# Mixture-of-experts stage: tokens sorted by expert through device memory, six products of a token pair with one expert instead of eight

### Which function is being tuned?

```
x = x + linear_attention(layernorm(x))                  # layer 0
n = layernorm(x)
e = argmax(softmax(n @ Wg.T))                           # expert 0 or 1 of each token
out0 = gelu(n @ W0a.T + b0a) @ W0b.T + b0b              # 256 -> 512 -> 256
out1 = relu(n @ W1a.T + b1a) @ W1b.T + b1b
x = x + (out0 if e == 0 else out1)
# layer 1: attention whose scores are taken between feature channels, q.T k summed over all tokens,
# and whose output rows are mixed by Wo (rows of Wo belong to tokens of x in that sum)
x = x + attention(layernorm(x));  x = x + ternary_ffn(layernorm(x))
```

### Which lines change?

The mixture is worked on in six units of 256 tokens. The own pair (pair 0) still meets both experts, in its own order (units 0 and 1). The other 768 tokens are written to device memory sorted by expert: VectorE takes a gate value straight from the rows of x (the gate's vector made mean-free once, `gd`), `rk` counts on TensorE how many tokens of the same expert lie ahead, VectorE turns that into a slot (`sl`), GpSimd scatters the rows (`sc`, six indirect DMAs with the token's number and two masks behind each row), and three DMAs bring them back into `xe`. The rows of Wo follow their tokens (`gw`, six gathers). Of the sorted pairs the first goes through expert 0, the last through expert 1 (units 2 and 5); two more units, 3 and 4, take the expert and the pair from two values loaded into registers (`ld`), so that the pair in which the experts meet gets both. For these units first-layer weights are copied by ScalarE (`wd`), both activations are made and one is overwritten, and operands are addressed by registers. The own pair's norm and turn stand ahead, the norms of the other pairs behind the reload. Loads of v and of the own rows of Wo are issued ahead of k and q.

```diff
-HB = 4
+W = 2 * P
+RT = TB - OWN
+ROW = C + 3
+ID, MASK = C, C + 1
+UNITS = 6
+UNIT_PAIR = (0, 0, 1, None, None, 3)
+UNIT_EXPERT = (0, 1, 0, None, None, 1)
+CHOSEN = (3, 4)
 HEAT = (7, 4, 4, 4, 6, 4, 6, 4, 4, 4, 4, 4)
 XSLOTS = 3
...
 PE_ORDER = """
 heat.0 wc.wk heat.4 T.0.0 T.0.1 wc.wq K.0 T.0.2 T.0.3 K.1 q.0 ks.0 K.2 q.1 K.3 X.0 X.1 ks.1 ks.2 ks.3 X.2 X.3 q.2 OT.0
-vk q.3 M OT.1 pr.0 OT.2 pr.1 OT.3 pr.2 pr.3 T.1.0 T.1.1 H.0.0.0 H.0.1.0 H.0.0.1 H.0.1.1 H.0.2 H.0.3 H.1.0 Y.0.0 H.1.1
-H.1.2 H.1.3 T.1.2 T.1.3 Y.0.1 H.2.0 H.2.1 H.2.2 Y.1.0 ws fs H.2.3 H.3.0 Y.1.1 Y.2.0 H.3.1 H.3.2 H.3.3 vt.0 vt.1 Y.2.1
-Y.3.0 Y.3.1 G.0 G.1 RW.0 G.2 G.3 RW.1 kb.0 kb.1 kb.2 s.0 s.1 RW.2 t.0 RW.3 t.1 U.0 U.1 o.0 o.1 heat.1 heat.5 T.3.0
-T.3.1 heat.2 h3.0 h3.1 h3.2 h3.3 y3.0 y3.1 y3.2 y3.3
+vk q.3 M OT.1 pr.0 OT.2 pr.1 OT.3 pr.2 rk.1 pr.3 rk.2 T.1.0 H.0.0 fs H.0.1 rk.3 vt.0 H.1.0 vt.1 H.1.1 Y.0 Y.1 T.1.1
+H.2.0 H.2.1 T.1.2 ld H.3.0 H.3.1 Y.2 T.1.3 H.4.0 H.4.1 Y.3 H.5.0 H.5.1 Y.4 ws Y.5 G.0 RW.0 G.1 G.2 RW.1 G.3 kb.0 kb.1
+kb.2 s.0 s.1 RW.2 t.0 RW.3 t.1 U.0 U.1 o.0 o.1 heat.1 heat.5 T.3.0 T.3.1 heat.2 h3.0 h3.1 h3.2 h3.3 y3.0 y3.1 y3.2 y3.3
 """
 ACT_ORDER = """
 W.wk T.0.0 T.0.1 W.wq K.0 T.0.2 T.0.3 W.w0a q.0 K.1 R.0.0 R.0.1 q.1 K.2 K.3 R.0.2 R.0.3 pre.gelu.0 W.w0b W.w1a W.w1b
-xk q.2 OT.0 q.3 M fa.0 OT.1 OT.2 fa.1 fa.2 OT.3 N.1.0 N.1.1 T.1.0 T.1.1 H.0.0 H.0.1 H.0.2 H.0.3 H.1.0 fa.3 W.wo3 N.1.2
-N.1.3 T.1.2 T.1.3 H.1.1 H.1.2 H.1.3 W.wo0 W.k H.2.0 H.2.1 H.2.2 H.2.3 H.3.0 W.wo1 H.3.1 ws N.2.1 H.3.2 H.3.3 R.2.0
-pre.exp.1 R.2.1 vt.0 N.2.2 vt.1 R.2.2 W.wo2 N.2.3 R.2.3 evG sx s.0 s.1 pre.gelu.2 t.0 evR t.1 U.0 U.1 T.3.0 T.3.1 h3.0
-h3.1 h3.2 h3.3
+xk q.2 OT.0 q.3 M fa.0 OT.1 OT.2 fa.1 fa.2 OT.3 N.1.0 T.1.0 fa.3 H.0.0 vt.0 H.0.1 vt.1 H.1.0 H.1.1 W.wo0 ld wd.3.0
+wd.3.1 wd.4.0 wd.4.1 T.1.1 N.1.2 H.2.0 H.2.1 T.1.2 N.1.3 H.3.0 H.3.1 T.1.3 H.4.0 H.4.1 N.2.1 H.5.0 H.5.1 W.wo1 R.2.0
+R.2.1 ws W.wo2 W.k N.2.2 R.2.2 W.wo3 N.2.3 R.2.3 pre.exp.1 evG sx s.0 s.1 pre.gelu.2 t.0 evR t.1 U.0 U.1 T.3.0 T.3.1
+h3.0 h3.1 h3.2 h3.3
 """
 DVE_ORDER = """
 S.0.0 lW.wk T.0.0 cq T.0.1 lW.wq S.0.1 K.0 N.0.0 T.0.2 N.0.1 T.0.3 S.0.2 K.1 lR.0.0 S.0.3 N.0.2 N.0.3 K.2 K.3 lD.0
-lD.1 nd.0 lN.0 xk nd.1 vk lD.2 nd.2 M lD.3 nd.3 pr.0 S.1.0 pr.1 S.1.1 pr.2 pr.3 T.1.0 T.1.1 S.1.2 S.1.3 lW.w0b.0
-lW.w1a.1 lH.0.0 lH.0.1 lH.0.2 lH.0.3 mk.0 mb.0 mk.1 Y.0.0 mb.1 T.1.2 T.1.3 lH.1.0 lH.1.1 lH.1.2 lH.1.3 lH.2.0 lH.2.1
-Y.0.1 Y.1.0 mk.2 mb.2 S.2.0 fs lH.2.2 N.2.0 lH.2.3 Y.1.1 ft.0 S.2.1 mk.3 lH.3.0 Y.2.0 lH.3.1 lW.wo3 lH.3.2 lH.3.3 mb.3
-Y.2.1 Y.3.0 S.2.2 ft.1 Y.3.1 S.2.3 lR.2.2 lR.2.3 ft.2 evG ft.3 lsx kb.0 kb.1 kb.2 s.0 s.1 p.0 pb.0 p.1 ft.4 ft.5 evR
+lD.1 nd.0 lN.0 xk nd.1 vk lD.2 nd.2 gd M lD.3 nd.3 pr.0 S.1.0 pr.1 mk.1 pr.2 sl.1 mk.2 pr.3 sl.2 T.1.0 mk.3 sl.3
+lW.w1a.1 fs lH.0.0 lW.w0b.0 lH.0.1 lW.w0b.1 mk.0 lH.1.0 lH.1.1 mb.0 Y.0 Y.1 S.1.1 N.1.1 T.1.1 S.1.2 T.1.2 S.1.3 lH.2.0
+lH.2.1 ld lH.3.0 lH.3.1 mb.1 Y.2 T.1.3 mb.2 lH.4.0 lH.4.1 Y.3 S.2.0 S.2.1 N.2.0 mb.3 lH.5.0 lH.5.1 Y.4 S.2.2 Y.5 S.2.3
+lW.wo3 lR.2.2 lR.2.3 ft.0 ft.1 ft.2 evG ft.3 lsx kb.0 kb.1 kb.2 s.0 s.1 p.0 pb.0 p.1 ft.4 ft.5 evR
 pb.1 wb.0 wb.1 ft.6 o.0 S.3.0 o.1 S.3.1 N.3.0 N.3.1 T.3.0 T.3.1 ft.7 h3.0 h3.1 lg.0 lg.1 h3.2 h3.3 lg.2 lg.3 y3.3
 """
 POOL_ORDER = """
-S.0.0 S.0.1 B.0.1 S.0.2 lR.0.1 S.0.3 lW.w0a.1 lR.0.2 lR.0.3 B.0.2 bdiff B.0.0 B.0.3 lN.1 lN.2 lN.3 lW.w1b.0 S.1.0
-S.1.1 lW.w0a.0 lW.w1b.1 lW.w0b.1 lW.w1a.0 S.1.2 S.1.3 B.1.0 B.1.1 B.1.3 B.1.2 wf S.2.0 S.2.1 lW.wo0 lW.k.1 lR.2.1
+S.0.0 S.0.1 B.0.1 S.0.2 lR.0.1 S.0.3 lW.w0a.1 lR.0.2 lR.0.3 B.0.2 bdiff B.0.0 B.0.3 lN.1 lN.2 lN.3 lW.w0a.0 S.1.0
+lW.w1a.0 sc.1 sc.2 sc.3 lW.w1b.0 lW.w1b.1 B.1.0 S.1.1 gw.1 S.1.2 gw.2 S.1.3 gw.3 B.1.1 B.1.2 B.1.3 wf S.2.0 S.2.1
+lW.wo0 lW.k.1 lR.2.1
 lW.k.0 lR.2.0 S.2.2 B.2.0 S.2.3 lW.wo1 lW.wo2 S.3.0 S.3.1 B.3.0
 """
 
@@ -104,6 +111,8 @@
...
+        def expert_of(u, turn_):
+
+            return 1 - turn_[u - CHOSEN[0]]
+
+        def biases_of(u, f, turn_):
+
+            if u in CHOSEN:
+                return cols[:, bass.ds(expert_of(u, turn_) * FT + (P + f), 1)]
+            return parts[("b0a", "b1a")[UNIT_EXPERT[u]]][:, f:f + 1]
+
+        def chosen_turns(eng):
+
+            eng.wait_ge(slot_ready, PAIRS)
+            return tuple(eng.value_load(turns[0:1, i:i + 1], min_val=0, max_val=1) for i in range(2))
+
...
+        def choose_weights(eng, u, part, turn_):
+
+            eng.wait_ge(w_lo["w0a"], 2)
+            eng.wait_ge(w_lo["w1a"], 2)
+            src = (first_h, first_l)[part][:, bass.ds(expert_of(u, turn_), 1), :]
+            dst = (wd_h, wd_l)[part][u][:].rearrange("p (a n) -> p a n", a=1)
+            if eng is nc.scalar:
+                last = nc.scalar.activation(dst, f32(src), ACT.Copy)
+            else:
+                last = eng.tensor_copy(dst, f32(src))
+            last.then_inc(wd_ready[part], 1)
...
             sp.wait_ge(pr_filled, PAIRS)
-            sp.dma_start(raw["wo"][:], wo).then_inc(wo_in, 16)
-            for k, src in (("k", qk), ("q", qq), ("v", qv)):
+            load("v", qv)
+            sp.dma_start(raw["wo"][:, 0:OWN, :], wo[:, 0:OWN, :]).then_inc(wo_in[0], 16)
+            for k, src in (("k", qk), ("q", qq)):
                 load(k, src)
 
             sp.dma_start(bvr[:], bv[0].partition_broadcast(P)).then_inc(w_in["bv"], 16)
+            sp.wait_ge(scattered, 16 * RT)
+            for g in range(PAIRS - 1):
+                rows_g = sorted_rows[g * W:(g + 1) * W, :].rearrange("(p i) c -> p (i c)", i=2)
+                sp.dma_start(xe[:, 2 * g:2 * g + 2, :].rearrange("p i c -> p (i c)"), rows_g).then_inc(routed_in[g], 16)
...
+                elif kind == "sc":
+
+                    p, = at
+                    pool.wait_ge(tables_set, 3)
+                    pool.wait_ge(slot_ready, p)
+                    pool.wait_ge(mask_ready, earlier(("mk",), ("mk", p), DVE_PLAN) + 1)
+                    pool.wait_ge(x1_added, p + 1)
+                    for t in (2 * p - OWN, 2 * p - OWN + 1):
+                        nc.gpsimd.indirect_dma_start(sorted_rows, bass.IndirectOffsetOnAxis(ap=slot_of[:, t:t + 1], axis=0),
+                                                     xe[:, t, :], None).then_inc(scattered, 16)
+                elif kind == "gw":
+
+                    p, = at
+                    pool.wait_ge(pr_filled, PAIRS)
+                    pool.wait_ge(routed_in[p - 1], 16)
+                    for t in (2 * p, 2 * p + 1):
+                        nc.gpsimd.indirect_dma_start(
+                            raw["wo"][:, t, :], None, wo.rearrange("p t c -> (p t) c"),
+                            bass.IndirectOffsetOnAxis(ap=xe[:, t - OWN, ID:ID + 1].bitcast(I32), axis=0)).then_inc(wo_in[p], 16)
...
+                    u, h = at
+                    act.wait_ge(h_filled, 2 * u + h + 1)
+
+                    wait(act, y_filled, u - 1)
+                    if u in CHOSEN:
+                        act.wait_ge(x1_added, PAIRS)
+                        wait(act, h_lo[h], u)
+                        other = expert_of(u, act_turns)
+                    banks = {f: ps[:, 2 + 2 * (u % 2) + h, f % 2 * W:(f % 2 + 1) * W] for f in (2 * h, 2 * h + 1)}
+                    if u in CHOSEN:
+                        biases_ = {f: biases_of(u, f, act_turns) for f in banks}
+                        for f, bank in banks.items():
+                            last = nc.scalar.activation(hidden[:, f * W:(f + 1) * W], bank, ACT.Relu, bias=biases_[f])
+                        last.then_inc(h_relu, 1)
+                        act.wait_ge(h_relu, 2 * (u - CHOSEN[0]) + h + 1)
+                        for f, bank in banks.items():
+                            spare = FT * W + f % 2 * W - f * W
+                            last = nc.scalar.activation(hidden[:, bass.ds(other * spare + f * W, W)], bank, ACT.Gelu,
+                                                        bias=biases_[f])
+                    else:
+                        func = (ACT.Gelu, ACT.Relu)[UNIT_EXPERT[u]]
+                        for f, bank in banks.items():
+                            nc.scalar.activation(hh[u % 2][:, f, :], bank, func, bias=biases_of(u, f, None))
+                            last = nc.scalar.activation(bank, bank, func, bias=biases_of(u, f, None))
+                    last.then_inc(h_act, 1)
...
+                elif kind == "gd":
+
+                    dve.wait_ge(tables_set, 3)
+                    nc.vector.tensor_copy(behind[:], behind_i[:])
+                    dve.wait_ge(gate_diff, 1)
+                    link(nc.vector.reduce_sum(gate_mean[:], row["g0"], AX.X))
+                    link(nc.vector.tensor_scalar(gate_mean[:], gate_mean[:], 1.0 / C, None, ALU.mult))
+                    link(nc.vector.tensor_scalar(row["g0"], row["g0"], gate_mean[:, 0:1], None, ALU.subtract))
                 elif kind == "mk":
 
                     p, = at
-                    dve.wait_ge(gate_diff, 1)
-                    dve.wait_ge(xn_ready, norm(1, p) + 1)
+                    dve.wait_ge(x1_added, p + 1)
```

(151 more changed lines are left out.)

150 lines of the change are left out of this document (80 added, 70 removed).

### What did one profiled run look like?

How to read it: one execution, slowest core, us unless ns; L and a number is a source line. 1 busy time by engine, 2 the same in 40 slices (tenths; PEclk the granted TensorE clock), 3 DMA queues, 4 the chain that set the end, 5 groups by cost and what they waited for, 6 DMA issues and landing times.

```text
span 134.9 us, 2471 instructions; the slowest of 8 cores (133.7 to 134.9 us)
## 1 busy us (share of the span) xinstructions
PE 129.5 (96%) x835; PEld 116.6 (86%) x835; DVE 99.0 (73%) x246; ACT 77.4 (57%) x147; POOL 65.3 (48%) x74
## 2 busy tenths in 40 slices
PE   6989999999999999999999999999999999998991
PEld 4769999998887989898979989999898888986990
DVE  2039999799875979655399998668398689986672
ACT  0075999985696499579913649905811047502720
POOL 4001278898679991399902079198980000015000
PEclk9999999999999999999999999999999999999999
DMA  4999999920003979600000000000000000000002
GB/s 121 240 300 260 291 348 265 325 92 5 0 2 78 287 278 291 239 1 0 0 5 0 2 0 0 5 0 0 0 0 0 5 0 0 0 0 5 5 0 78
DMA packets 3037, 11.91 MB, mean 88 GB/s; under 512 B 336, under 2 KB 848, under 8 KB 2384
## 3 DMA queue, kind: packets, MB, share of 16 engines
q1 hardware_dynamic: 3024, 11.74, 28.8%
HBM read 11.48 MB, written 0.26 MB: 87 GB/s over the span
## 4 chain that ended last, share of the span: by engine, by line
PE 79%; DVE 8%; DMA 6%; issue 2%; POOL 1%; ACT 1%; DVEq 0%; SPq 0%; ACTq 0%; POOLq 0%
PE ps L923 63%; PE ps L914 10%; DMA x<-in_x 6%; PE ps L959 3%; DVE den L747 1%; PE ps L1004 1%; DVE den L750 1%; DVE qk L407 1%; POOL rstd L492 1%; PE ps L938 1%; DVE stats L691 1%; DVE Q L416 1%; PE ps L1181 1%; PE ps L1100 1%; DVE rden L751 1%
## 5 line engine op out<-in xcount | busy, mean ns | idle before, releaser
L492 POOL TENSOR_TENSOR rstd<-mv,mhalf 128x2 f32<-128x2 f32 (+1 forms) x14 | 10.0, 713 | 43.5 <-DVE mv L697 43.5
L594 ACT ACTIVATE hh<-ps,cols 128x512 fp32r<-128x512 f32 x16 | 11.3, 707 | 10.1 <-PE ps L923 10.1
L518 POOL TENSOR_TENSOR x<-x,rowc 128x512 f32<-128x512 f32 x10 | 12.9, 1300 | 7.4 <-ACT xn L382 4.8
L691 DVE BATCH_NORM_STATS2 stats<-x 128x6 f32<-128x256 f32 x26 | 9.8, 416 | 7.1 <-DMA x<-in_x 6.8
L359 DVE TENSOR_TENSOR hl<-ps,hh 128x512 fp32r<-128x512 f32 x16 | 10.9, 688 | 5.3 <-ACT ps L595 5.0
L382 ACT ACTIVATE xn<-x,shift,rstd 128x256 f32<-128x256 f32 x14 | 7.6, 594 | 5.8 <-POOL shift L500 5.8
L595 ACT ACTIVATE ps<-ps,cols 128x512 f32<-128x512 f32 x16 | 10.9, 681 | 0.0
L554 ACT ACTIVATE xTh<-ps 128x512 fp32r<-128x512 f32 (+1 forms) x10 | 5.2, 558 | 8.4 <-PE ps L959 8.4
L938 PE MATMUL ps<-ones 128*128 128x512 f32 x25 | 8.5, 484 | 1.3 <-DVE ones L669 1.3
L706 DVE TENSOR_TENSOR xTl<-ps,xTh 128x512 fp32r<-128x512 f32 (+1 forms) x10 | 6.2, 632 | 3.6 <-ACT xTh L554 3.6
L793 DVE SCALAR_TENSOR_TENSOR x<-ps,mask,x 128x256 f32<-128x256 f32 x16 | 7.0, 477 | 2.5 <-PE ps L923 2.4
(11 more groups left out here) (210 smaller groups left out, 416.9 us busy)
## 6 DMA issues: line engine op xcount, KB each, us to landing
...
```

The costliest lines, as they stand in the source:

```text
L492: nc.gpsimd.tensor_tensor(rstd[:, n % 4, 0:w], mv[:, n % 4, 0:w, 1], mhalf[:, 0:w], ALU.pow).then_inc(rstd_ready, 1)
L518: nc.gpsimd.tensor_tensor(xs, xs, bias.to_broadcast([P, 2, C]), ALU.add).then_inc(biased, 1)
L594: nc.scalar.activation(hh[e][:, f, :], bank, func, bias=bias)
L691: last = nc.vector.bn_stats(stats[:, n % 8, i, 0:6], x[:, t, :])
```

### How fast was the old version?

| | |
|---|---|
| time, median of 3 runs | 136.94 us (136.93 to 136.97) |
| span of the profiled execution, slowest core | 134.9 us (cores 133.7 to 134.9) |
| granted TensorE clock | 1.00 on seven cores, 0.996 on one |
| TensorE busy | 129.5 us, 96% of the span |
| VectorE busy | 99.0 us, 73% |
| ScalarE busy | 77.4 us, 57% |
| GpSimd busy | 65.3 us, 48% |
| DMA | 11.9 MB, its queue 28.8% of the 16 engines' span |
| chain that ended last | TensorE 79%, VectorE 8%, DMA 6% |

### What did the forecast say?

The prediction took TensorE to bound the mixture without a gap: -11.5 for matmuls left out, +1.0 +1.5 +1.5 +5.3 +2 +1.1 for additions, sum +0.9 us, so 137.9 us, range 132.8 to 142.5.

### Faster or slower?

The edit cost 29.2% of the run time.

The changed kernel takes 177.01 us (median of 4 runs, 176.81 to 177.43) against 136.95 us: 1.292 times the kernel before, 95% interval 1.290 to 1.294, so 40.1 us slower. The forecast was 137.9 us with a range up to 142.5. An execution can fall into a slower state in which the cores of a die show a lower granted clock, whatever the kernel: in the experiments one of the three runs with the fold of Wo cut (179.64 us) was in it and is left out, as are three of the six with the orders changed and the fold whole, and all runs of the kernel before at 140.40 us were in it, so that what was measured beside them carries no interval.

A forecast was written before the change was run, and what follows sets the result against it.

The forecast's parts named there:

- the premise on which its sum rests: Through the mixture the chain of waits lies on TensorE without a gap; fewer matmuls save time, every new wait adds it.
- two visits fewer save 11.5 us: In the mixture, leaving out two visits of a pair, each 5.76 us of TensorE matmuls, takes 11.5 us off.
- 5.3 us for the first sorted pair's norm: After unit 1's add, TensorE idles until the first sorted pair is normalised and turned: 5.3 us added, the largest term.
- The tail: The Gram matrix now ends right ahead of the product that reads it: 1.1 us added.
- The gate work ahead of the mixture: Before the first turn, the mean-free gate vector adds 1.0 us and gate values of two pairs add 1.5 us.
- The third pair's rank products and the wait for low weights: Rank products on TensorE and the wait for low weights behind them: 1.5 us added.
- The round trip: Scatter to device memory and reload should be hidden under units 0 and 1, with no time added.
- Register loads and register-addressed matmuls: On TensorE, register loads and slower issue of matmuls addressed by registers add 2 us, a guess.
- A lower clock after the long idle stretch: A risk named for times above the forecast: the clock drops after TensorE's long idle stretch; no size or own chance given.
- A scatter that outlasts units 0 and 1: A risk named for times above the forecast: the scatter is not hidden by these units; no size or own chance given.

### Why was the prediction wrong?

The forecast was 137.9 us; the kernel takes 177.0. The step that failed is the premise on which its sum rests: that in the mixture the chain of waits lies on TensorE without a gap, so that matmuls left out are time saved, and that sorting adds one new wait, 5.3 us ahead of the first sorted pair. What the runs showed instead follows.

**Main cause.** After the change TensorE no longer sets the pace: units 2 to 5 run as one serial chain of norm, turn (transposition and its high and low part), product, activation and low part over four engines, in orders of work that make nothing ahead for the next pair. TensorE's idle time went from 5.4 to 42.9 us. With the same work in other orders (the three sorted pairs normalised one after another as soon as they are back, their turns placed between products, GpSimd's bias additions made early, k and Wo rounded early) the kernel took 159.8 us, 1.169 (1.164 to 1.175) of the kernel before: orders alone are about 17 of the 40.1 us. ScalarE shows it in the changed kernel: unit 2's activations stood behind the next pair's norm until 74.5 us, and the next pair's turn, in PSUM at 75.6, behind the activations until 77.4. The 17 us are not all this chain: rounding k early alone gave 3.1 of them, and part is that the bias additions left VectorE's way (the next cause). What the order of norms and turns is worth by itself was not run.

**Second cause, GpSimd beside VectorE.** A cast of 128x512 from SBUF to SBUF took VectorE 5.88 us while GpSimd added biases and began to fold Wo (add up its tiles), and 0.43 us in the next unit, with GpSimd idle. TensorE waited 12.0 us for what stood behind it. With the fold cut to one column the wait was 4.8 us and the kernel took 169.3 and 170.5 us, about 7 less. The Trainium skill, page SBUF — State Buffer, section "Who interferes with whom", says that a VectorE instruction in a two-port mode, which a cast can enter, and a GpSimd one exclude each other for a whole instruction, the one that issues second being blocked, and that a VectorE operation with two SBUF inputs contends with a GpSimd one that reads SBUF. The trace agrees on who disturbs whom: the cast and the low parts with two SBUF inputs grew (2.71 us against 0.69), while in the kernel before low parts read from PSUM took 0.69 us beside the same fold (timelines of VectorE and GpSimd before):

```profile
61.46 0.69 DVE L359 TENSOR_TENSOR hl<-ps,hh 128x512 fp32r<-128x512 f32 x1 [0.22 <-ACT ps L595]
...
61.16 4.90 POOL L397 TENSOR_TENSOR scratch<-scratch,wo_raw 128x1024 f32<-128x1024 f32 x2
```

It shows a longer block than one instruction: the cast lasted through three additions of 1.18 us, and in the changed kernel through the first pass of the fold as well. The prediction priced the units whose expert is chosen at run time by their matmuls and did not see that their hidden rows now lie in SBUF, where VectorE's passes over them meet GpSimd.

**The step "two visits fewer save 11.5 us".** A visit is a pair of tiles meeting one expert. Its price, 5.76 us of matmuls at 0.12 us each, is right as TensorE work, and wrong as time. In the kernel before, with two visits left out, no sorting, and GpSimd's low parts of k and Wo moved ahead, the time fell by 1.4 us (135.28 beside 136.72, ratio 0.990, 0.988 to 0.992); without that move it was 137.9 beside 140.4 us, 2.5 less, without an interval. In the first of these the mixture took about 7.7 us less, and the next stage about 6.5 us more, since the Gram matrix waited 3.8 us for layer 1's rows and then ran at half clock for a stretch. The other engines' work, in the orders in which it was written, came just behind a TensorE that was busy for 96% of the span. With 1.4 to 2.5 us in place of the 11.5 the forecast's sum is +9.9 to +11.0 us instead of +0.9, an estimate; the rest of the 40.1 us is in the two causes above and in what stays open.

**The step "5.3 us for the first sorted pair's norm".** TensorE was to stand idle until that pair is normalised and turned. Right for the first pair: 5.6 us from the add of unit 1's result to unit 2's first product. It was counted once. The second and third sorted pair pay again, because their statistics, norms and turns stand behind the previous unit in three orders: 7.6 and 8.2 us from turn to turn on ScalarE, where a unit has 5.76 us of matmuls, and 12.0 us of waiting for the low part of the third.

**The tail, "1.1 us ahead of the product with k".** That wait is 0.6 us. But the stretch from the first Gram product to the first product with k went from 11.3 to 24.1 us: GpSimd's low parts of k waited for a rounding that ScalarE now makes late. Moving that one pass of 1.1 us early gave 173.9 us, 3.1 less. The order lists in the diff show the move; the prediction did not read them for ScalarE and GpSimd.

**Steps that held, and one that was short.** The gate work ahead of the mixture (the gate's vector and the gate values) was given 2.5 us, and that stretch grew by 2.8 with the first two rank products in it. The third pair's rank products and the wait for low weights were given 1.5 us, and the wait for w0b's low part alone is 2.7: VectorE's pass over it took 3.39 us beside GpSimd's low part of w1b, and 0.68 with the scatters left out. The round trip was said to hide behind units 0 and 1: without scatter and reload the kernel took 175.0 us, 2.0 less, and that wait of 2.7 us was gone. Register loads and register-addressed matmuls were given 2 us, a guess, and such matmuls start every 0.12 us like the others (timeline of TensorE, second product of unit 3):

```profile
105.86 0.28 PE L1092 MATMUL ps<-second_h,hh 128*128 x1
105.98 0.28 PE L1092 MATMUL ps<-second_l,hh 128*128 x1
106.10 0.28 PE L1092 MATMUL ps<-second_h,hh 128*128 x1
```

**The named risks.** A lower clock after the long idle stretch did come, 0.89 to 0.90 over the span, and it is a small part: with idle products in the waits it was 0.96 to 0.99 and the time 178.2 us. In that run the Gram matrix began its products with low rows about 2.2 us sooner after the mixture's start, and eight idle products on the path (1.9 us) and a longer stretch at half clock (1.2 us) took it back. A scatter that outlasts units 0 and 1 did not come.

**What stays open.** The kernel with the orders changed is still 23 us above the kernel before. With the fold cut as well its ratio is 1.111 instead of 1.169 (on different chips), and without the need to sort first, and without scatter and reload, 1.069. The remaining 0.07, some 9 us, holds the gate work ahead (2.8 us by the trace), and for the rest no run here isolates a cause.
